# Moving scans, row spreads and conversions in the first stage of an eight-layer kernel, and placing unread matrix products in three pauses

## The chip, the cores and the metric

The kernel runs on one core of a Trainium2 chip. The metric is the device time of one execution in microseconds (us); less is better. The core's engines are TensorE (PE in the profile; its weight loads are PEld), VectorE (DVE), ScalarE (ACT), GpSimd (POOL) and SyncE (SP), which here only starts transfers. Each engine works through its own instructions in program order and waits on counting semaphores that the others raise.

## The reference

An activation `x` of 32 sequences x 64 tokens x 128 features (float32) goes through eight layers, each of the form `x = x + f(layernorm(x))`. Only the first two, the seventh and the eighth are touched by the change.

```python
# layer 1: gated linear attention (mLSTM) in matrix form, 4 heads of 32
log_fg = log_sigmoid(fg);  cs = cumsum(log_fg)               # fg, ig: gates from [q, k, v]
log_D = cs - shift(cs).T + ig.T, causal;  m = max(log_D, axis=-1)
C = (q @ k.T / sqrt(32)) * exp(log_D - m)
h = C / (max(|sum(C)|, exp(-m)) + 1e-8) @ v                  # k = v = ctx
out = layernorm_per_head(h) * (1 + out_w)
# layer 2: mixture of 8 experts (128 -> 256 -> 128, GELU), the top 2 chosen by a router
# layer 7: attention with 16 heads of 8;   layer 8: a quantised MLP (128 -> 512 -> 128)
```

Layers 3 to 6 are an attention with length mask, a second mixture, a decoder block with two masked attentions, and a ternary product.

## The kernel before

All weights and activations stay in SBUF. The 2048 tokens form 16 tiles of 128 tokens; two tiles are a pair, and every stage goes through the 8 pairs (PAIRS = 8, PT = 256 tokens). The order of work on each engine is written out by hand, engine by engine. Every product that TensorE puts into a PSUM bank raises `banks_filled`; `act_emptied` and `dve_emptied` count the banks that ScalarE and VectorE have read, and a bank is filled again when the count says so.

**The opening.** `first_vector` takes the statistics of all tiles, normalises pair after pair (`apply(p)`), and TensorE transposes each pair and multiplies the gate weights (`gates(p)` in `first_tensor`). The 16 tiles are two halves of four pairs, f = 0 and 1. A half's gate rows come out of its last `gates` product; ScalarE takes them over (`gates_taken_by`), VectorE takes magnitudes (`magnitudes`), ScalarE an exponential and a logarithm (`logarithms_by`), and VectorE's `scans(f)` makes the running sums, the running maxima (`g_made`), a right operand from them (`rhs_made`) and the row maxima (`m_made`). In `first_vector` all of `scans(0)` stands ahead of `apply(7)`, the last normalisation.

**The first stage's loop** (`lstm_tensor`, `lstm_scalar`, `lstm_vector`, `lstm_pool`). For pair p TensorE makes `values(p)`, `exponents(p)` (the decay matrix's exponent, from left operands that POOL writes in `spread(p)` and the right operand of `scans`), `products(p)` (queries times keys) and `heads(p)`; it works one pair ahead. `values`, `exponents` and `products` of p + 1 are made in pass p, then `heads(p)`. At p = 0 and p = 2 TensorE first waits for `m_made` 1 and 2, because row maxima of a half are transposed there. ScalarE makes `decay(p)` (an exponential) and stages queries (`queries(p)`). VectorE multiplies both (`decayed(p)`), then in pass p: `sums(p)` (row sums and variances), `residual(p - 1)`, `scale(p)` once POOL has taken the power -1/2, `decayed(p + 2)`, `ending(p - 1)` (the next layer's norm). POOL's pass is the power, the root of the norm, and the weighting by `out_w`. Before the loop VectorE's `converts()` turns integer inputs into floats and compares 128x2048 positions with the lengths (`neg_len`); `masks()` in pass 0 and a conversion in pass 6 scale `neg_len` and `neg_mask`, of 128x2048 elements each. Both masks are read in later layers only.

**The mixture** (`moe`). For each pair TensorE makes a routing product, 8 products `up0` to `up7` with `down0` to `down3` between them, ScalarE the GELU, VectorE the weighting of each `down` (`combine`, L1093). TensorE transposes the last pairs of the stage before between `up` products: pair 5 ahead of the route, pair 6 after `up1`, pair 7 after `down2`. VectorE's work of pair p + 1 begins with the sort of the routing (L1030) and the sum over experts.

**Layer 7** (`att3_tensor`, `att3_scalar`): in a pass, ScalarE's order is exponential of tile 0, two copies, the two halves of the transposed probabilities of tile 0 (`store_probs`), exponential of tile 1 (`soft_exp`), and so on. **Layer 8** (`hid3_tensor`): TensorE spreads the largest magnitude, issues two products that nothing reads (`keep_busy`, 128x128 by 128x512 each), then the first MLP product.

## Time and profile before

| what | us |
|---|---|
| median of 3 runs (1127.64 to 1130.52) | 1129.52 |
| the profiled execution, as a run | 1129.02 |
| its span, first to last instruction | 1127.3 |
| TensorE busy in the span | 996.3 (88%) |
| VectorE busy | 789.1 (70%) |
| ScalarE busy | 554.7 (49%) |
| GpSimd busy | 235.5 (21%) |

All times in views are us from the span's start unless marked ns. The profiled execution lies 1.7 us above its span. The page's row of granted clock shows TensorE at 0.967 of full speed over the whole span; the clock has two levels, 1.2 and 2.4 GHz (0.50 and 1.00 in the views).

### The profile page before, as it was taken

To read this page: it belongs to the slowest core of one execution; us is meant where nothing else is said; L and a number is where in the kernel's file an instruction comes from. 1 tells how busy PE (TensorE), PEld (TensorE's weight loads), DVE (VectorE), ACT (ScalarE), POOL (GpSimd) and SP (SyncE) were. 2 spreads that over 40 slices of the span, in tenths; PEclk is the share of its full clock that TensorE was granted. 3 is DMA by queue.
4 is the path that set the end of the run, shared out by engine and by line. 5 is a ranking of instruction groups with operands and counts; after the bars stand their busy time and mean duration, and the time that the engine had idled before them with its cause. 6 is when DMAs were issued, how large, how long until landed. Compare 5 with 4: busy or idle time off the path is not lost.

```text
span 1127.3 us, 33269 instructions
## 1 busy us (share of the span) xinstructions
PE 996.3 (88%) x12391; PEld 799.7 (71%) x12391; DVE 789.1 (70%) x1896; ACT 554.7 (49%) x1066; POOL 235.5 (21%) x247
## 2 busy tenths in 40 slices
PE   3869999988999997899979999988999988888877
PEld 3658888866777775788858877767778776556536
DVE  6676667487777776556397577657777678887777
ACT  1344334644565553343355655545566553445533
POOL 4563212122222220332010000000000002235300
PEclk9689999998999998999999999999999999999979
DMA  9300000000000000000000000000000000000001
GB/s 360 147 2 1 0 0 0 1 1 2 1 0 0 0 0 1 1 1 1 1 2 1 0 0 0 1 2 2 0 0 0 1 2 1 1 1 0 1 1 38
DMA packets 5925, 16.21 MB, mean 14 GB/s; under 512 B 729, under 2 KB 4962, under 8 KB 5218
## 3 DMA queue, kind: packets, MB, share of 16 engines
q1 hardware_dynamic: 5858, 15.29, 3.5%
q8 instruction: 46, 0.75, 0.3%
q14 instruction: 21, 0.17, 0.0%
HBM read 14.24 MB, written 1.05 MB: 14 GB/s over the span
## 4 chain that ended last, share of the span: by engine, by line
PE 57%; DVE 14%; issue 13%; DVEq 8%; ACT 3%; POOL 2%; DMA 0%; POOLq 0%; ACTq 0%
PE banks L1800 9%; PE banks L1873 5%; PE banks L1845 5%; PE banks L1507 4%; PE banks L1833 3%; PE banks L975 3%; PE banks L1202 3%; PE banks L1861 2%; PE banks L1550 2%; PE banks L1422 2%; PE banks L1624 2%; PE banks L1537 1%; PE banks L965 1%; PE banks L2337 1%; PE banks L1590 1%
## 5 line engine op out<-in xcount | busy, mean ns | idle before, releaser
L1808 ACT ACTIVATE work<-banks 128x512 f32<-128x512 f32 x128 | 74.9, 600 | 70.8 <-PE banks L1800 70.8
L363 POOL TENSOR_TENSOR rstd<-var,nhalf 128x2 f32<-128x2 f32 x64 | 45.6, 712 | 296.5 <-DVE var L334 289.3
L1403 ACT ACTIVATE work<-work 128x1024 f32<-128x1024 f32 x64 | 68.0, 1062 | 43.9 <-DVEq L1399 26.5
L1800 PE MATMUL banks<-xT_all,weights 128*128 (+1 forms) x384 | 86.2, 380 | 2.3 <-ACT work L1922 1.6
L1956 DVE TENSOR_TENSOR work<-banks,neg_mask 128x512 f32<-128x512 f32 x64 | 40.8, 685 | 63.2 <-PE banks L1833 61.9
L1800 PEld LDWEIGHTS banks<-xT_all,weights 128*128 128x128 f32 x384 | 71.5, 190 | 13.7 <-ACT work L1922 2.4
L1013 ACT ACTIVATE work<-banks,weights 128x256 f32<-128x256 f32 x128 | 53.6, 472 | 56.2 <-PE banks L965 55.4
L1429 ACT ACTIVATE work<-banks 128x512 f32<-128x512 f32 x128 | 67.5, 605 | 14.8 <-PE banks L1422 7.7
L1873 PEld LDWEIGHTS banks<-weights,work 128*128 128x128 f32 x512 | 58.4, 191 | 14.9 <-ACT work L1922 14.9
L975 PE MATMUL banks<-weights,work 128*128 128x128 f32 x512 | 63.1, 276 | 5.4 <-DVE work L1093 5.0
L975 PEld LDWEIGHTS banks<-weights,work 128*128 128x128 f32 x512 | 60.9, 191 | 9.5 <-ACT work L1013 8.1
L1916 ACT ACTIVATE work<-banks 128x512 f32<-128x512 f32 x64 | 34.7, 595 | 59.8 <-PE banks L1861 59.7
L1873 PE MATMUL banks<-weights,work 128*128 128x128 f32 x512 | 60.8, 276 | 3.7 <-ACT work L1922 3.7
L387 ACT ACTIVATE xT_all<-banks 128x256 f32 (+1 forms) x64 | 25.2, 394 | 78.2 <-PE banks L374 78.2
L965 PE MATMUL banks<-xs,weights 128*128 128x256 f32 x256 | 62.2, 390 | 0.0
L1413 DVE TENSOR_TENSOR work<-work,small 128x1024 f32<-128x1024 f32 x48 | 59.0, 1230 | 3.6
L1409 DVE TENSOR_REDUCE small<-work 128x16 f32<-128x1024 f32 x48 | 58.2, 1212 | 0.0
L1422 PE MATMUL banks<-ident,work 128*128 128x128 f32 x384 | 48.8, 281 | 8.9 <-DVE work L1413 8.2
L1727 DVE TENSOR_TENSOR work<-banks,work 128x512 f32<-128x512 f32 x64 | 39.7, 683 | 21.3 <-PE banks L1537 21.3
L1422 PEld LDWEIGHTS banks<-ident,work 128*128 128x128 f32 x384 | 44.1, 144 | 14.6 <-DVE work L1413 9.6
L965 PEld LDWEIGHTS banks<-xs,weights 128*128 128x128 f32 x256 | 47.9, 195 | 5.7
L1766 POOL TENSOR_TENSOR weights<-work 128x512 f32<-128x512 f32 x28 | 42.6, 1524 | 43.5 <-ACT work L1665 43.5
(348 smaller groups left out, 2288.2 us busy)
## 6 DMA issues: line engine op xcount, KB each, us to landing
weights<-wpack SPq DMA_DIRECT2D x1, 5381.5 KB, 32.1
weights<-wpack SPq DMA_DIRECT2D x1, 2060.0 KB, 12.8
weights<-wpack SPq DMA_DIRECT2D x1, 2049.0 KB, 17.2
weights<-wpack SPq DMA_DIRECT2D x1, 1160.5 KB, 19.5
x_all<-x_in SPq DMA_DIRECT2D x2, 512.0 KB, 4.9
ctxT_all<-ctxT_in SPq DMA_DIRECT2D x1, 1024.0 KB, 6.3
out<-x_all SPq DMA_DIRECT2D x8, 128.0 KB, 1.8
rows<-rows_in SPq DMA_DIRECT2D x1, 832.0 KB
```

The lines of the kernel that those rows point to most:

```text
L965: ins = pe.matmul(bk[:, c * PT:(c + 1) * PT], upw[:, 2 * j + c, :], xs[:], start=True, stop=True)
L975: ins = pe.matmul(bk[:, (2 * u + e) * D:(2 * u + e + 1) * D], hT[:, k, u * P:(u + 1) * P], dnw[:, k, :], start=(c == 0), stop=(c == 1))
L1013: ins = act.activation(hT[:, 2 * j + c, :], bank(ring.bank(name))[:, c * PT:(c + 1) * PT], ACT.Gelu, bias=w("m0_upb")[:, 2 * j + c:2 * j + ...
L1403: act.activation(sm[:, u, :], sm[:, u, :], ACT.Exp, scale=scale).then_inc(h["exp"].sem, 1)
L1409: v.reduce_sum(rs[:, u, :], every, AX)
L1413: v.tensor_tensor(every, every, rs[:, u, :, None].to_broadcast([P, 16, S]), ALU.mult) \
L1422: ins = pe.transpose(bank(s.bank(name))[:, c * P:(c + 1) * P], sm[:, u, 512 * half + c * P:512 * half + (c + 1) * P], ident[:])
L1429: act.activation(pT[:, u, 4 * half:4 * half + 4, :].rearrange("p c t -> p (c t)"), bank(s.bank(f"p{u}{half}")), ACT.Copy).then_inc(act_emp ...
L1800: ins = pe.matmul(bank(ring.bank(f"qk{c}"))[:, j * PT:(j + 1) * PT], wt[:, 2 * (c % 4) + j, :], cols(src, p), start=True, stop=True)
L1808: act.activation(dst.rearrange("p c t -> p (c t)"), bank(ring.bank(f"qk{c}")), ACT.Copy) \
L1845: pe.matmul(bank(ring.bank(f"v{c}")), vsrc[:, u * P:(u + 1) * P], wv[:, 4 * n:4 * n + 4, :].rearrange("p c f -> p (c f)"), start=True, sto ...
L1873: ins = pe.matmul(ybank[:, u, :], oT[:, u, c, :], wo[:, c, :], start=(c == 0), stop=(c == 7))
```

## The change

Seven edits. (1) `scans(f)` is cut into `forget_sums(f)` and `running_maxima(f)`, moved out of `first_vector`; `apply(7)` now stands between the two for half 0. `magnitudes(1)`, `forget_sums(1)` and `running_maxima(1)` move into `lstm_vector`, the last of them into pass 0, behind `decayed(2)`. (2) ScalarE does `decay(0)` ahead of the second half's logarithms, and takes over `queries(1)` from POOL. (3) POOL's `spread(4)` to `spread(7)` move into passes 0 and 1 and `constants()` into pass 2. (4) The conversions move into the mixture: `converts()` behind the weighting of `down1` of pair 0, both mask scalings (`masks()`) behind the whole weighting of pair 0. (5) Unread products: four in the first stage's last pass, ahead of the transposition of pair 5; two at the end of layer 7; three instead of two in layer 8. (6) In layer 7 the second half of tile 0's probabilities is stored behind the exponential of tile 1. (7) POOL takes a power of two columns as its third piece of work, ahead of the other memsets.

```diff
...
+        def forget_sums(v, f):
...
+            v.tensor_tensor(ig, ig, lf, ALU.add)
+            v.drain()
+
+        def running_maxima(v, f):
+
+            here = slice(P * f, P * f + P)
+            v.tensor_tensor(lstm_g[:, here], lstm_ig[:, here], lstm_cs[:, here], ALU.subtract).then_inc(g_made, 1)
...
+            v.tensor_tensor_scan(lstm_G[:, here], restart_neg[0:64, here], lstm_g[:, here], -NEG, ALU.add, ALU.max)
...
+            v.tensor_tensor(lstm_rhs[32:64, f, :, :, :],
...
+                .then_inc(rhs_made, 1)
+            v.tensor_tensor(lstm_m[0:32, here], lstm_cs[0:32, here], lstm_G[0:32, here], ALU.add) \
+                .then_inc(m_made, 1)
...
-            magnitudes(0)
+            magnitudes(v, 0)
             apply(6)
-            scans(0)
+            forget_sums(v, 0)
             apply(7)
-            magnitudes(1)
-            scans(1)
+            running_maxima(v, 0)
...
+
+        def keep_busy(pe, k, n):
+
+            for _ in range(n):
+                pe.matmul(bank(k), ident[:], ctxT_all[:, 0:2 * PT], start=True, stop=True)
...
                 heads(p)
+                if p == PAIRS - 1:
+                    pe.wait_ge(*s.emptied(0, f"n{p - 2}"))
+                    keep_busy(pe, s.bank(f"n{p - 2}"), 4)
                 if p >= 2:
                     turn_normed(pe, g_of(s, p) - 1)
...
             values(0)
+            decay(0)
             logarithms_by(act, 1)
-            decay(0)
+            act.wait_ge(selectors_made, 1)
+            queries(1)
             maxima(0)
...
-            def masks():
-
-                v.tensor_scalar(neg_len[:], neg_len[:], -NEG, None, ALU.mult)
-                v.drain().then_inc(converted, 1)
...
+            magnitudes(v, 1)
             decayed(0)
-            converts()
+            forget_sums(v, 1)
+            v.wait_ge(rest_in, 96)
+            v.tensor_scalar(lstm_ow.rearrange("p (u d) -> p u d", u=2), row("out_w"), 1.0, None, ALU.add) \
+                .then_inc(ow_made, 1)
             decayed(1)
...
                 sums(p)
                 if p >= 1:
                     residual(p - 1)
-                else:
-                    masks()
                 scale(p)
                 if p + 2 < PAIRS:
                     decayed(p + 2)
-                elif p + 2 == PAIRS:
-                    v.tensor_scalar(neg_mask[:], mask_u8, -NEG, None, ALU.mult)
+                if p == 0:
+                    running_maxima(v, 1)
                 if p >= 1:
                     ending(p - 1)
...
             selectors(0, 0, 4)
             queries(0)
             spread(0)
-            queries(1)
             spread(1)
-            constants()
             selectors(0, 4, 8)
+            spread(2)
+            spread(3)
             selectors(1, 0, 8)
-            for p in range(2, PAIRS):
-                spread(p)
             g.wait_ge(ow_made, 1)
...
+                if p < 2:
+                    spread(2 * p + 4)
+                    spread(2 * p + 5)
+                if p == 2:
+                    constants()
...
+                def converts():
+
+                    v.tensor_copy(lensf[:], lens_i)
+                    v.tensor_copy(ternw[:], tern_i)
+                    v.drain()
+                    v.tensor_scalar(ternw[:], ternw[:], -1.0, None, ALU.add)
+                    v.wait_ge(consts_made, 1)
+                    v.reduce_sum(headmask8[:], headmask[:].rearrange("p (g j) -> p j g", j=8), AX)
+                    v.tensor_tensor(neg_len[:].rearrange("p (b k) -> p b k", k=S),
+                                    iseq[:, None, :].to_broadcast([P, B, S]),
+                                    lensf[:, :, None].to_broadcast([P, B, S]), ALU.is_ge)

+                def masks():
+
+                    v.tensor_scalar(neg_len[:], neg_len[:], -NEG, None, ALU.mult)
+                    v.tensor_scalar(neg_mask[:], mask_u8, -NEG, None, ALU.mult)
+                    v.drain().then_inc(converted, 1)
...
                         ins.then_inc(dve_emptied, 1)
+                        if ring is s.body and isinstance(p, int) and j == 1:
+                            converts()
                     v.drain()
...
                 combine(s.body, 0, 0)
+                masks()
                 prog[att1][5](v)
...
                     turn_normed(pe, g_of(s, p))
                     heads_turned(ring, i, "o_last")
                     result(p)
+                    keep_busy(pe, 5, 2)
...
-                store_probs(act, ring, i, 0)
+                store_probs(act, ring, i, 0, halves=(0,))
                 soft_exp(act, p, 1, 8.0 ** -0.5, h3)
+                store_probs(act, ring, i, 0, halves=(1,))
                 if turn:
                     store_turned(act, g_of(s, p) - 1, p - 2)
                 store_probs(act, ring, i, 1)
...
-            keep_busy(pe, 5, 2)
+            keep_busy(pe, 5, 3)
...
-            g.memset(ident[:], 0.0)
             g.memset(nhalf[:], -0.5)
             g.memset(euler[:], 2.718281828459045)
+            g.drain()
+            g.tensor_tensor(iota8[:, 0:2], euler[:, 0:2], nhalf[:, 0:2], ALU.pow)
+            g.memset(ident[:], 0.0)
             g.memset(headmask[:], 1.0)
...
```

The moved functions are unchanged in what they compute, except that `out_w`'s addition, formerly the first line of `converts()`, stands by itself in `lstm_vector`.

## Rows read from the trace of the kernel before

**Rows 1.** Chain of waits, 0 to 130 us (start, us, what, count).

```profile
18.33 0.89 PE banks L592 x8
...
27.82 3.43 PE banks L592 x16
```

**Rows 2.** VectorE's timeline, 20 to 60 us (start, us, line, operation, count [idle before]).

```profile
23.22 0.28 DVE L528 TENSOR_TENSOR work<-work 64x128 f32<-64x128 f32 x1
...
24.54 1.40 DVE L532 TENSOR_TENSOR work<-work,neg_hsel 32x512 f32<-32x512 f32 x1
...
26.49 0.58 DVE L477 TENSOR_SCALAR xr<-x_all,small 128x128 f32<-128x128 f32 x2
...
35.83 0.97 DVE L532 TENSOR_TENSOR work<-work,neg_hsel 32x512 f32<-32x512 f32 x1
...
38.80 2.28 DVE L813 TENSOR_TENSOR neg_len<-iseq,lensf 128x2048 f32<-128x2048 f32 x1
...
41.91 0.17 DVE L771 TENSOR_TENSOR small<-small 128x8 f32<-128x8 f32 x1 [0.16 <-issue]
...
47.37 0.17 DVE L771 TENSOR_TENSOR small<-small 128x8 f32<-128x8 f32 x1 [0.17 <-issue]
...
53.22 0.17 DVE L771 TENSOR_TENSOR small<-small 128x8 f32<-128x8 f32 x1 [0.84 <-ACT small L740]
```

**Rows 3.** Granted clock by stretch: from:to, length, busy PE, PEld, DVE, ACT, POOL, PEclk.

```profile
24.30:27.70 3.40, 0.57 (x3) 0.57 (x4) 2.66 (x5) 0.00 (x0) 2.72 (x7) 0.57 1.23 528
...
38.00:55.00 17.00, 16.14 (x163) 12.00 (x165) 12.11 (x40) 5.99 (x17) 6.49 (x7) 0.51 0.01 3
```

**Rows 4.** ScalarE's timeline, 30 to 40 us: a pair of query copies.

```profile
36.40 0.91 ACT L714 ACTIVATE work<-xT_all,qmask 128x256 f32<-128x256 f32 x2 [0.17 <-PEq L643]
```

**Rows 5.** TensorE's timeline, 30 to 86 us.

```profile
34.50 1.08 PE L654 MATMUL banks<-work 128*64 128x256 f32 x8
35.51 0.67 PE L638 MATMUL banks<-work,ctxT_all 64*64 64x128 f32 x16
...
46.14 0.31 PE L683 MATMUL banks<-ident,work 32*128 32x32 f32 x1
...
50.98 1.92 PE L668 MATMUL banks<-work 64*64 64x33 f32 x32 [0.41 <-DVE work L787]
...
61.46 1.12 PE L668 MATMUL banks<-work 64*64 64x33 f32 x32 [0.32 <-issue]
...
82.10 3.76 PE L965 MATMUL banks<-xs,weights 128*128 128x256 f32 x8
85.90 0.57 PE L374 MATMUL banks<-ident,xn 128*128 128x128 f32 x2
```

**Rows 6.** VectorE's timeline, 78 to 103 us.

```profile
78.49 1.23 DVE L831 TENSOR_SCALAR neg_mask<-work 128x2048 f32<-128x2048 uint8 x1
...
97.69 0.76 DVE L1093 TENSOR_TENSOR work<-banks,small 128x256 f32<-128x256 f32 x2 [3.40 <-PE banks L975]
...
102.02 0.17 DVE L1030 COPY small<-banks 128x16 f32<-128x16 f32 x1 [0.18 <-PE banks L965]
```

**Rows 7.** GpSimd's timeline, 0 to 13 us: the first two powers.

```profile
10.36 2.06 POOL L2818 TENSOR_TENSOR small<-small,nhalf 128x4 f32<-128x4 f32 x2 [9.04 <-DVE small L467]
```

**Rows 8.** ScalarE's timeline, 1020 to 1090 us: layer 7, passes 3 and 7; layer 8.

```profile
1025.55 1.08 ACT L1429 ACTIVATE work<-banks 128x512 f32<-128x512 f32 x2
1026.50 1.08 ACT L1403 ACTIVATE work<-work 128x1024 f32<-128x1024 f32 x1
...
1069.56 1.06 ACT L1403 ACTIVATE work<-work 128x1024 f32<-128x1024 f32 x1 [1.10 <-DVEq L1399]
...
1089.73 0.69 ACT L2581 ACTIVATE work<-banks,weights 128x512 f32<-128x512 f32 x1 [6.27 <-PE banks L2570]
```

**Rows 9.** TensorE's timeline, 1020 to 1090 us: layer 7, pass 3; layer 8's unread products.

```profile
1027.86 1.09 PE L2337 MATMUL banks<-ident,work 128*128 128x128 f32 x8 [0.51 <-ACT work L1403]
...
1084.21 3.78 PE L2078 MATMUL banks<-ctxT_all,ident 128*128 128x512 f32 x4
```

More of the change, by code:

```diff
@@ L1424, in probs_turned, with store_probs @@
                 ins.then_inc(banks_filled, 1)
-        def store_probs(act, s, i, u, pT=pT):
-            for half in range(2):
+        def store_probs(act, s, i, u, pT=pT, halves=(0, 1)):
+            for half in halves:
                 act.wait_ge(banks_filled, s.filled(i, f"p{u}{half}"))
```

59 lines of the change are left out of this document (17 added, 42 removed).

## The prediction

> **What bounds the kernel now.** I read the chain of waits first: up to about 100 us it hops between all engines, then follows TensorE and VectorE in the mixture. Six of the seven edits lie before 103 us, so I went through each engine's timeline there, then through layers 7 and 8, which two edits touch, and took the granted clock by stretch last.
>
> In the opening the second half of the gates is late because of an order: VectorE starts the running maxima of half 0 at 23.22, and `apply(7)` comes after them at 26.49 [rows 2]. TensorE meanwhile has nothing, the clock falls (0.57 granted over 24.3 to 27.7) [rows 3], and the last 16 gate products take 3.43 us at the low clock, up to 31.25, where eight at the full clock took 0.89 [rows 1]. From there the chain runs through the second half's scans, the 128x2048 comparison of 2.28 us on VectorE, and into the loop. I mark a pass by S(p), the start of `sums(p)`: S(0) = 41.91, S(1) = 47.37, S(2) = 53.22 [rows 2]. S(2) waited for TensorE, which ran at the low clock from 38 to 55 (0.51) [rows 3]. In the mixture's beginning the point that counts is the transposition of pair 6 at 85.90: it follows directly on two `up` products at the low clock (3.76 for 8 matmuls) [rows 5], and VectorE gets there at the same moment.
>
> **Opening: apply(7) ahead of the maxima.** `apply(7)` moves from 26.49 to 23.22 and ends (0.58) at 23.8. TensorE transposes at 23.9, so its idle stretch shrinks to some 0.4 us. I take it that the clock stays high: then 0.45 for the transposition and 2 x 0.89 = 1.78 for the gates [rows 1], end at 26.1 instead of 31.25. The other bound is the low clock: 31.25 - 3.27 = 28.0.
> The maxima of half 0 take 26.49 - 23.22 = 3.27, from 23.8 to 27.05; `rhs_made` comes some 0.6 earlier, at 26.5. That is just when TensorE has made `values(0)`: `exponents(0)` 1.08 and `products(0)` 0.67 [rows 5] end near 28.3.
>
> **To S(0).** ScalarE's `decay(0)` is a pass over 128x512, at most 0.6 (two take 1.08) [rows 8], over at about 28.4. Behind it the logarithms of half 1 (two passes over 64x128; I allow 0.7), 29.1; `queries(1)` 0.91 [rows 4], 30.05. This is a new wait: `products(1)` stands ahead of `heads(0)` on TensorE and now hangs on ScalarE. `products(1)` 0.67 and its drain, 31.1; `heads(0)` 1.12 at the full clock [rows 5], 32.2; ScalarE's row sums, and S(0) = 32.5. VectorE meanwhile does `decayed(0)`, `forget_sums(1)`, `out_w` and `decayed(1)` inside this chain, since the comparison is gone. Before 41.91: **-9.4**.
>
> **Pass 0 carries the second maxima.** They stand between `decayed(2)` and `sums(1)`, on the path: S(1) - S(0) was 5.46; `masks()` cost nothing in it, as VectorE was waiting for the power. Now come 3.27 at most, and 0.43 less if the right operand takes 0.97 as for half 1 instead of 1.40 as for half 0 [rows 2]. POOL's `spread(4)` and `spread(5)` run beside it, so I take 3.2: S(1) = 32.5 + 5.46 + 3.2 = 41.15, **-6.2**.
> The Trainium skill (SBUF — State Buffer, section "Who interferes with whom") says that VectorE and GpSimd share one pair of ports as an exclusive lock, so that an instruction with two SBUF inputs waits until a GpSimd instruction that reads SBUF is over. By it the contended row of 1.40 is the normal one here, and the sum would be 0.1 us longer; the two rows agree with that.
>
> **Pass 2 waits for TensorE.** `heads(1)` is over by about 36; then TensorE waits for `m_made` 2, new in this place, until 41.0. Behind that wait stand the transposition of the maxima, `values(3)`, `exponents(3)`, `products(3)` and `heads(2)`, and ScalarE and VectorE wait for these. After five idle microseconds I expect the low clock: the same sequence took 52.90 - 46.14 = 6.76 there [rows 5], so `heads(2)` ends at 47.8 and S(2) = 48.1, **-5.1**. At the full clock TensorE would be done in time and S(2) = 41.15 + 5.46 = 46.6, -6.6.
> POOL's spreads 6 and 7 in pass 1 and `constants()` in pass 2 fall into its waits for VectorE: 0. In later passes nothing else changes, so -5.1 is carried to pass 6.
>
> **Conversions.** `neg_mask` (1.23) leaves pass 6, where it stood between `scale` and the next `sums` [rows 6]: -1.2, and up to -1.8 since POOL's weighting and VectorE's norm beside it ran slow; I take **-1.5**. In the mixture `converts()` goes behind `down1`, where VectorE idles 3.40 us until `down2` [rows 6]; it needs 2.28 plus about 0.7 of small pieces, so it costs 0, and without that cover its whole 3 us. `masks()` goes behind `down3`. There VectorE is not waiting: the sort of pair 1 at 102.02 began 0.18 us after the work before it, and everything of pair 1 (sum over experts, weights, `combine`, for which TensorE waits) is behind it. Two passes of the size of `neg_mask`, 2 x 1.23 = **+2.45**. Bounds 0 (if pair 1 had slack) and 2.7.
>
> **Unread products in the first stage.** Four of them follow `heads(7)`. At the full clock each takes half of 3.78 / 2 = 1.89 [rows 9], together 3.8. They keep the clock up for the route and the first `up`s, but these then wait for VectorE's pair 6, which TensorE already met on time [rows 5]: -0.1. If the clock falls all the same, in that wait, `up2` to `down1` cost up to 1.7 more.
>
> **The early power.** The first two powers start at 10.36 though the variances were there before [rows 7]. If an early power moves that start, TensorE still waits for VectorE's gate spreading: -0.1. If it doesn't, the identity is behind one more power of half of 2.06: +1.0 at most. I take -0.1.
>
> **Layer 7.** In passes 1 to 6 the exponential of tile 1 starts behind two stores (1025.55, then 1026.50), and TensorE waits 0.51 for it [rows 8, 9]. With one store ahead it can start up to 0.48 earlier; VectorE's argument may cap that, so 0.4 x 6 = 2.4. In pass 7 the exponential waits 1.10 for VectorE [rows 8], the second half now waits with it, and TensorE's first heads wait for that half: +0.6. Together **-1.8**, between 0 and -2.4.
>
> **Layer 8.** Two products now fill the pause behind the last result, 3.8 at most, about as long as the pause. If they raise the clock, the three next take 3 x 0.95 = 2.84 instead of 3.78, and the first MLP product some 0.9 less until the GELU at 1089.73 [rows 8, 9]: **-1.8**. If the clock stays low, the third costs +1.9.
>
> **Sum.** -0.1 - 5.1 - 1.5 + 2.45 - 0.1 - 1.8 - 1.8 = -7.95. Against the profiled execution's own 1129.02 that is 1121.1; its span of 1127.3 becomes 1119.4. The median of the runs is 0.5 above that execution, so I say 1121.2.
>
> **Rivals.**
> *Full clock in pass 2* (-1.5, and a little at the mixture's start): 1119.5. For it: `values` and `exponents` come early in the burst. Against: 17 us of such work stayed low [rows 3].
> *The clock falls at 24 us as before.* Gates end at 28.0, and values, exponents and products run low: S(0) is some 3.4 later, all else shifts: 1124.5. For it: 24.3 to 27.7 before [rows 3], and TensorE has a second small gap there. Against: it now has work in that stretch.
> *The gain is taken back:* the clock falls at 24 us and again in the mixture's first pair (+1.7) or in pass 3 (+1.4): 1126 to 1127, no change.
> *Slower: TensorE keeps the low clock through the loop.* Place: the five-microsecond wait for `m_made` 2. Price: a pass at the low clock is 6.76 and a pair of transpositions, 7.1, against some 5.3 for VectorE's; `heads(2)` at 47.8, `heads(6)` 28.4 later at 76.2, `heads(7)` at 78.8, four unread products at 1.89 each at 86.4, then transposition, route and two `up`s of 3.76 end at 91.4, not 85.9: +5.5, +2.45 for the masks, -3.6 for layers 7 and 8: 1133.4. It decides once four of the six passes are low. The Trainium skill (TensorE: Matmul & The Clock Gate, "HAM oscillation — how this bites in real kernels") describes a loop in which every wait costs the clock anew; by it this would be the case, 1133. Against it, the trace before left the low level at 55 us in the same loop.
>
> **How the numbers follow.** A measurement of this kernel tells about 0.3% (3.4 us) from no change: the bound is 1126.1. Chances: forecast 0.50, full clock in pass 2 0.15, clock falling at 24 us 0.18, taken back 0.12, slower 0.05. The first three are faster (0.83). The range from 1117.5 (every open term at its better bound but one) to 1125.5 (clock falling at 24 us, and a microsecond) holds these three nearly whole; the forecast's own range is 1119 to 1123.
>
> **What would show it.** Right: `apply(7)` near 23.2, gates over near 26, S(0) near 32.5, S(1) near 41, S(2) near 48; the sort of pair 1 right behind the two mask scalings; exponentials of tile 1 0.4 earlier against the first store; three unread products in 2.9 us in layer 8. Wrong: granted clock of 0.5 between 24 and 28 us, `products(1)` waiting for ScalarE well beyond 30 us, the comparison reaching past `down2`, or a loop in which `sums` wait for TensorE in every pass.

## The result and the profile after

The changed kernel takes 1127.22 us in the median (20 runs, 1122.84 to 1130.06), the kernel before 1130.01 (20 runs): a ratio of 0.9973, 95% interval [0.9963, 0.9983], or some 3.0 us faster. The forecast was 1121.2, with a range of 1117.5 to 1125.5. The direction is right, but only about a third of the forecast gain came. The profiled execution took 1126.02 (span 1124.3), 3.0 less than the one of before.

GpSimd's timeline of the changed kernel, the opening (start, duration; in brackets the idle time ahead and what ended it):

```profile
10.86 0.73 POOL L2842 TENSOR_TENSOR iota<-euler,nhalf 128x2 f32<-128x2 f32 x1 [9.89 <-issue]
11.56 0.20 POOL L2843 MEMSET ident<- 128x128 f32 x1
12.12 1.99 POOL L2836 TENSOR_TENSOR small<-small,nhalf 128x4 f32<-128x4 f32 x2
14.08 0.70 POOL L2851 TENSOR_SCALAR_AFFINE_SELECT ident<-ident 128x128 f32<-128x128 f32 x1
```

The early power is asked for behind two memsets that are over by 1.0, and begins at 10.86: about when the first roots began before [rows 7]. So the start did not move. The memsets, the roots (12.12 instead of 10.36) and the identity now queue behind it. Over all the profiles below the first power begins at 9.95 to 11.63 in the seven with the early power (mean 10.57) and at 10.08 to 10.80 in the seven without it (mean 10.40).

VectorE's timeline, opening and loop, then the mixture's beginning:

```profile
25.12 0.60 DVE L511 TENSOR_SCALAR xr<-x_all,small 128x128 f32<-128x128 f32 x2
25.64 0.28 DVE L478 TENSOR_TENSOR work<-work 64x128 f32<-64x128 f32 x1
...
34.70 0.17 DVE L781 TENSOR_TENSOR small<-small 128x8 f32<-128x8 f32 x1 [0.16 <-issue]
...
41.80 0.17 DVE L781 TENSOR_TENSOR small<-small 128x8 f32<-128x8 f32 x1 [0.16 <-issue]
...
48.14 0.17 DVE L781 TENSOR_TENSOR small<-small 128x8 f32<-128x8 f32 x1 [0.16 <-ACT small L755]
...
90.33 2.28 DVE L1086 TENSOR_TENSOR neg_len<-iseq,lensf 128x2048 f32<-128x2048 f32 x1
93.25 0.76 DVE L1111 TENSOR_TENSOR work<-banks,small 128x256 f32<-128x256 f32 x2 [0.64 <-PE banks L975]
...
96.33 1.23 DVE L1092 TENSOR_SCALAR neg_len<-neg_len 128x2048 f32<-128x2048 f32 x1
97.47 1.22 DVE L1093 TENSOR_SCALAR neg_mask<-work 128x2048 f32<-128x2048 uint8 x1
...
100.07 0.17 DVE L1030 COPY small<-banks 128x16 f32<-128x16 f32 x1 [0.18 <-issue]
```

`apply(7)` (L511 at 25.12) stands ahead of the maxima. S(0), S(1), S(2) are 34.70, 41.80, 48.14, where before they were 41.91, 47.37, 53.22 [rows 2]. The comparison at 90.33 ends ahead of `down2` (which is still waited for, 0.64): hidden. The two scalings at 96.33 and 97.47 are not: between them and the sort of pair 1, at 100.07 (102.02 before [rows 6]), stand only small preparations without a wait of over 0.2.

TensorE's timeline in the loop, at the mixture's beginning, in its pair 1, and near 900 us:

```profile
41.70 0.31 PE L693 MATMUL banks<-ident,work 32*128 32x32 f32 x1 [3.85 <-DVE work L487]
...
71.00 3.70 PE L621 MATMUL banks<-ctxT_all,ident 128*128 128x512 f32 x8
...
79.89 0.44 PE L374 MATMUL banks<-ident,xn 128*128 128x128 f32 x2 [2.43 <-DVE xn L341]
80.17 2.90 PE L965 MATMUL banks<-xs,weights 128*128 128x256 f32 x8
82.86 2.65 PE L975 MATMUL banks<-weights,work 128*128 128x128 f32 x16
...
111.45 3.65 PE L975 MATMUL banks<-weights,work 128*128 128x128 f32 x16 [4.25 <-DVE work L1111]
...
896.35 2.38 PE L1854 MATMUL banks<-work 64*64 64x64 f32 x128 [1.07 <-ACT work L1450]
900.37 2.28 PE L1882 MATMUL banks<-work 64*64 64x64 f32 x125 [1.65 <-issue]
904.05 0.33 PE L1882 MATMUL banks<-work 64*64 64x64 f32 x3 [1.40 <-issue]
```

Three things to see. The unread products (71.00) run at the full clock, but behind the pause of 2.43 us for pair 6 the next products take 2.90 and 2.65, where 1.89 and 1.95 are their times at the full clock: the clock is low. In pair 1 TensorE waits 4.25 us behind VectorE's scalings, and the clock is low again (3.65 for 16 matmuls). And near 900 us, in an attention layer that the change does not touch, TensorE twice waits for nothing that the profile shows ("issue"), 1.65 + 1.40; the kernel before has one such wait there, of 1.13.

TensorE's windows (length, busy time, granted clock, DMA share, GB/s) show where the clock is low, the last two rows being layer 7's first passes and layer 8:

```profile
20.00:35.00 15.00, 13.35 (x154) 1.00 1.05 450
35.00:50.00 15.00, 10.19 (x135) 0.77 0.17 71
50.00:70.00 20.00, 15.96 (x238) 0.83 0.01 2
70.00:95.00 25.00, 21.98 (x147) 0.93 0.00 1
95.00:125.00 30.00, 25.75 (x158) 0.94 0.00 1
995.00:1010.00 15.00, 12.21 (x165) 0.89 0.01 1
1070.00:1110.00 40.00, 32.33 (x174) 1.00 0.02 5
```

The opening keeps the full clock, as forecast; where 24.3 to 27.7 was at 0.57 before [rows 3], 20 to 35 is at 1.00. In layer 7 and at the end:

```profile
1068.28 1.06 ACT L1424 ACTIVATE work<-work 128x1024 f32<-128x1024 f32 x1 [1.59 <-DVEq L1420]
1069.25 0.58 ACT L1450 ACTIVATE work<-banks 128x512 f32<-128x512 f32 x1
...
1086.83 0.69 ACT L2599 ACTIVATE work<-banks,weights 128x512 f32<-128x512 f32 x1 [4.56 <-PE banks L2588]
```

These are ScalarE's rows: the last pass's exponential waits 1.59 (1.10 before [rows 8]) and the second half's store stands behind it; the first GELU comes at 1086.83 (1089.73 before).

For all kernels I use distances between starts of VectorE's statistics (BATCH_NORM_STATS2), which every layer ends a pair with. Columns: A, start of pair 0's in the first stage; B, on to pair 5's; C, on to pair 0's of the mixture; D, on to pair 1's; F, the attention's pass that holds the waits at 900 us; G, six passes of layer 7; H, its last; T, from there to the end of the span. All in us. "Issue" is the sum of TensorE's waits of that name over 0.5 us between 125 and 1000 us. All come from one profiled execution each; the ratio to before, with its 95% interval, is from 5 to 20 runs.

| kernel | A | B | C | D | F | G | H | T | issue | ratio to before |
|---|---|---|---|---|---|---|---|---|---|---|
| before | 49.01 | 27.45 | 31.72 | 17.01 | 22.68 | 65.81 | 8.01 | 48.35 | 11.3 | |
| changed | 43.43 | 28.04 | 34.76 | 18.82 | 24.65 | 63.51 | 8.35 | 46.29 | 12.5 | 0.9973 [0.9963, 0.9983] |
| changed, again | 45.02 | 28.05 | 33.04 | 18.51 | 24.66 | 63.50 | 8.70 | 47.75 | 14.0 | 0.9981 [0.9968, 0.9994] |
| no early power | 42.09 | 30.60 | 33.06 | 18.58 | 24.38 | 63.51 | 8.19 | 46.26 | 12.8 | 0.9979 [0.9959, 0.9998] |
| masks covered | 44.64 | 27.58 | 30.93 | 17.00 | 24.11 | 63.35 | 8.61 | 47.80 | 16.0 | 0.9948 [0.9927, 0.9969] |
| before + layer 7's order | 48.19 | 27.19 | 32.04 | 17.00 | 22.58 | 63.55 | 8.44 | 47.80 | 11.0 | 0.9992 [0.9972, 1.0012] |
| before + layer 8's products | 48.75 | 27.67 | 31.59 | 17.01 | 22.68 | 65.49 | 7.29 | 49.23 | 13.4 | 0.9997 [0.9979, 1.0014] |
| no unread products in stage 1 | 42.66 | 28.00 | 33.60 | 19.49 | 22.58 | 63.32 | 8.60 | 47.82 | 10.9 | 0.9973 [0.9952, 0.9995] |
| late transposition | 43.38 | 30.64 | 33.05 | 18.63 | 24.33 | 63.48 | 8.19 | 46.26 | 9.5 | 0.9970 [0.9954, 0.9987] |
| two products in the pause of pair 6 | 42.75 | 30.59 | 33.59 | 20.00 | 22.60 | 63.43 | 8.95 | 46.22 | 9.7 | 0.9942 [0.9918, 0.9965] |
| together | 41.18 | 28.87 | 30.75 | 17.00 | 24.08 | 63.48 | 7.81 | 47.76 | 9.5 | 0.9927 [0.9905, 0.9950] |
| three products in the loop's pause | 42.31 | 27.32 | 33.05 | 19.90 | 22.87 | 63.46 | 8.53 | 48.64 | 10.7 | 0.9945 [0.9930, 0.9961] |
| all pauses filled | 41.85 | 27.27 | 30.67 | 17.01 | 22.68 | 63.33 | 7.29 | 46.69 | 9.0 | 0.9869 [0.9849, 0.9889] |
| before + stage 1's products | 49.86 | 27.33 | 33.26 | 17.00 | 24.11 | 65.77 | 7.29 | 47.82 | 15.2 | 1.0007 [0.9996, 1.0019] |

Changed less before: A -5.58, B +0.59, C +3.04, D +1.81, F +1.97, G -2.30, H +0.34, T -2.06; these sum to -2.2, and the other 0.8 of the span's 3.0 lies between the columns, in layers that the change leaves alone. In the repetition the same differences are A -3.99, B +0.60, C +1.32, D +1.50, F +1.98, G -2.31, H +0.69, T -0.60: the losses in D and F come in both, those in C and the gains in A and T differ by 1.5 to 1.7.

### The profile page after: what moved, and what is told of

Its sections match the earlier page's. It is cut to its first block, busy times and chain, and to the rows that moved or that the text cites. A ratio compares the mean times of both kernels' runs of the same rounds, so it can differ in the third digit from the quotient of the medians.

```text
span 1124.3 us, 33301 instructions
## 1 busy us (share of the span) xinstructions
PE 992.3 (88%) x12405; PEld 795.7 (71%) x12405; DVE 790.2 (70%) x1896; ACT 556.5 (49%) x1068; POOL 234.7 (21%) x247
## 4 chain that ended last, share of the span: by engine, by line
PE 57%; DVE 15%; issue 13%; DVEq 9%; ACT 3%; POOL 2%; POOLq 1%; ACTq 0%
PE banks L1821 9%; PE banks L1894 5%; PE banks L1866 5%; PE banks L1528 4%; PE banks L975 3%; PE banks L1854 3%; PE banks L1223 3%; PE banks L1571 2%; PE banks L1882 2%; PE banks L1443 2%; PE banks L1645 2%; PE banks L1558 1%; DVE xn L341 1%; PE banks L1611 1%; DVEq L1981 1%
## 5 line engine op out<-in xcount | busy, mean ns | idle before, releaser
L975 PE MATMUL banks<-weights,work 128*128 128x128 f32 x512 | 65.4, 282 | 8.1 <-DVE work L1111 7.7
L975 PEld LDWEIGHTS banks<-weights,work 128*128 128x128 f32 x512 | 63.3, 198 | 12.4 <-ACT work L1013 6.2
L1894 PEld LDWEIGHTS banks<-weights,work 128*128 128x128 f32 x512 | 58.4, 191 | 14.7 <-ACT work L1943 14.7
L1894 PE MATMUL banks<-weights,work 128*128 128x128 f32 x512 | 60.8, 276 | 3.6 <-ACT work L1943 3.6
```

The lines of the kernel that those rows point to most:

```text
L975: ins = pe.matmul(bk[:, (2 * u + e) * D:(2 * u + e + 1) * D], hT[:, k, u * P:(u + 1) * P], dnw[:, k, :], start=(c == 0), stop=(c == 1))
L1894: ins = pe.matmul(ybank[:, u, :], oT[:, u, c, :], wo[:, c, :], start=(c == 0), stop=(c == 7))
```

## The experiments

**The changed kernel without its early power**

```diff
-            g.tensor_tensor(iota8[:, 0:2], euler[:, 0:2], nhalf[:, 0:2], ALU.pow)
```

with the memsets in the old order.

> The changed kernel without the early power: GpSimd begins with the memsets in the old order, and its first power is again that of the first roots. Theory A (the first power cannot begin before about 10.4 us, whoever asks for it, so the early one only pushes the memsets, the roots and the identity behind it): the first roots begin at 10.4 again and not at 12.1, the opening ends 1.8 us earlier, S(0) near 32.9 instead of 34.7, and the kernel is 1.5 to 2 us faster than the changed one, 1125.4. Rival B (the early power did bring the later powers forward; the first roots were late for another cause): the first roots come later than 12.1, and the kernel is 0.5 to 1 us slower than the changed one. Rival C (the shift of the whole beginning moves the stretches of low clock, which give it back): first roots at 10.4, but the total within 0.5 us of the changed one.

1126.98 us, 0.9979 [0.9959, 0.9998]. GpSimd's timeline:

```profile
10.53 2.05 POOL L2836 TENSOR_TENSOR small<-small,nhalf 128x4 f32<-128x4 f32 x2 [9.19 <-DVE small L501]
```

The place is as theory A says: first roots 1.6 earlier, and column A shorter by 1.3 (S(0) at 33.35). The whole time doesn't differ from the changed kernel by what can be measured (C). In the profiled execution the loop ran at the low clock from 38.8 to 62.7, and B is 2.6 longer.

**The changed kernel with the masks covered**

```diff
+                else:
+                    v.tensor_scalar(neg_mask[:], mask_u8, -NEG, None, ALU.mult)
                 scale(p)
...
+                            if ring is s.body and isinstance(p, int):
+                                masks()
                             continue
```

where `masks()` holds only the scaling of `neg_len`, behind the `combT` copy.

> The changed kernel with both scalings of masks() put where VectorE waits anyway: that of neg_mask in pass 0 of the first stage, in the wait for GpSimd's power (1.81 us idle), that of neg_len behind the combT copy of the mixture's first pair (1.15 us idle ahead of down3). Theory A (the 2.45 us of masks() stand on the path, and the TensorE pause of 4.25 us that they cause in pair 1 is what lets the clock fall at 111 us): the sort of pair 1 begins 2.3 us earlier, TensorE's pause there is near 2, no low clock between 111 and 115, and pair 1 ends some 4 us earlier; the kernel 3 to 4 us faster than the changed one, 1123 to 1124. Rival B (the clock falls there whatever the pause): only 2.3 us, 1125. Rival C (the earlier work is given back, as VectorE's scaling in pass 0 delays scale(0) and the one before down3 delays down3): under 1 us.

1123.52 us, 0.9948 [0.9927, 0.9969]: theory A. TensorE in pair 1 waits 1.66 instead of 4.25, and the same 16 matmuls run at the full clock:

```profile
108.18 2.05 PE L977 MATMUL banks<-weights,work 128*128 128x128 f32 x16 [1.66 <-DVE work L1114]
```

C falls to 30.93 and D to 17.00, the time of before. So the scalings cost twice: 2.45 us of VectorE, and 1.5 to 3.0 more in D, through TensorE's pause and the clock (D is 18.5 to 20.0 in all seven profiles with the scalings on the path, 17.0 in all seven without). The excess follows the low stretch at 107 to 118 us: 1.5 to 1.8 in the four profiles where it lasts 3.4, 2.5 to 3.0 in the three where it lasts 6.8. One price came back with the scaling in pass 0: beside it GpSimd's power takes 2.48 instead of the 1.64 of the changed kernel, and the pass 7.95 instead of 7.10. The kernel before had paid the same, with `masks()` in that place (GpSimd's timeline, this kernel and before):

```profile
36.43 2.48 POOL L900 TENSOR_TENSOR small<-small,nhalf 128x8 f32<-128x8 f32 x1 [3.03 <-DVE small L789]
```

```profile
43.29 2.50 POOL L903 TENSOR_TENSOR small<-small,nhalf 128x8 f32<-128x8 f32 x1 [5.23 <-DVE small L779]
```

**Layer 7's order alone, on the kernel before**

```diff
-                store_probs(act, ring, i, 0)
+                store_probs(act, ring, i, 0, halves=(0,))
                 soft_exp(act, p, 1, 8.0 ** -0.5, h3)
+                store_probs(act, ring, i, 0, halves=(1,))
```

> The kernel before with the change's order of stores in layer 7 alone (one half of tile 0's probabilities stored ahead of the exponential of tile 1, the other behind it). Theory A (six passes gain 0.3 to 0.48 each, the last loses 1.06, since its first heads wait for the second half, which waits for the exponential): minus 1.9 and plus 1.1, 0.8 us faster than the kernel before; with the low clock in its first two passes that the changed kernel showed at 1002 to 1006 (plus 1.5), 0.6 us slower. Rival B (the clock stretch in layer 7 belongs to what ran ahead of the layer and not to the new order): the low clock stays where it was before (994 to 998) and the gain is 0.8. Rival C (the store order makes no difference by itself): passes of 10.9 as before.

1128.46 us, 0.9992 [0.9972, 1.0012]: in the whole time not to be told from no change. By the columns it is theory A: G is 2.26 shorter (0.38 a pass), H 0.43 longer; against a last pass at the full clock with the old order (7.29, next experiment) it is 1.15 longer. A stretch of low clock lay at 1003.7 to 1007.2, near that of the changed kernel (1002.5 to 1005.9); but the kernel before has one of the same length at 994.2, and the repetition of the changed kernel none, so the new order is not what brings it.

**Layer 8's products alone, on the kernel before**

```diff
                     result(p)
+                    keep_busy(pe, 5, 2)
...
-            keep_busy(pe, 5, 2)
+            keep_busy(pe, 5, 3)
```

> The kernel before with two unread products behind the last result of layer 7 and three instead of two ahead of layer 8's first product. Theory A (these products keep the clock up from the last result on, so the low stretch of 1076 to 1090 is gone): the first MLP products and the GELU behind them begin 1.5 to 2 us earlier, the whole end 2 to 2.8 us earlier; 2 to 2.8 us faster than the kernel before. Rival B (the end gains only since layer 7's last pass and its clock were already changed): low clock still at 1076 to 1090, and the third product adds up to 1.9 us: slower by 0 to 2 us.

1127.97 us, 0.9997 [0.9979, 1.0014]: no change that can be measured, and by the trace rival B. TensorE's timeline:

```profile
1077.27 1.88 PE L2078 MATMUL banks<-ctxT_all,ident 128*128 128x512 f32 x4
1081.40 0.41 PE L374 MATMUL banks<-ident,xn 128*128 128x128 f32 x2 [2.25 <-DVE xn L341]
...
1083.21 5.49 PE L2078 MATMUL banks<-ctxT_all,ident 128*128 128x512 f32 x6
```

The two products run at the full clock, yet in the pause behind them it falls, and the three cost 5.49. In the changed kernel's first profile the three ran at the full clock, in its repetition not:

```profile
1082.96 2.84 PE L621 MATMUL banks<-ctxT_all,ident 128*128 128x512 f32 x6
```

```profile
1084.11 4.24 PE L621 MATMUL banks<-ctxT_all,ident 128*128 128x512 f32 x6
```

T goes with this. Of the eleven profiles with these products, the three take 2.84 in five, where T is 46.22 to 46.69 (mean 46.3); they take 4.24 to 5.49 in six, where T is 47.75 to 49.23 (mean 48.2). Without the products T is 47.80 to 48.35 (three profiles, mean 48.0). So the forecast's 1.8 is there when the clock is up, and nothing when it is not: 0.7 in the mean of the eleven.

**The changed kernel without the four unread products of the first stage**

```diff
-                    keep_busy(pe, s.bank(f"n{p - 2}"), 4)
```

> The changed kernel without the four unread products behind heads(7) in the first stage; nothing else. Theory A (instruction fetch: these products, eight matmuls in the trace, push TensorE's later program on by eight, and with that the place in the attention layer near 900 us where TensorE waits for nothing that the profile shows): the single wait of about 1.1 us behind the first 7 of the 64x64 products of the kernel before comes back in place of the two that add up to 2.5 to 3.05 in the changed kernel and in both of its variants so far, which is 1.4 to 1.9 us from there on. Rival B (those waits come from the state of the transfers at that time and not from the program's layout): two waits of 2.5 to 3 us together remain. For the stage itself: the products hid the stretch up to 75 us and left the low clock to the pause of pair 6 (80.6 to 84.0, 1.6 us); without them the low clock should come in the earlier pause of 3.9 us and the transposition of pair 6, the two first ups and down0 run low: 1 to 2 us slower at the combine of down3, or the same if the clock falls at 80 anyway. In sum within 1 us of the changed kernel, 1126 to 1127.5.

1126.63 us, 0.9973 [0.9952, 0.9995]. Near 900 us TensorE is as in the kernel before:

```profile
897.72 0.34 PE L1879 MATMUL banks<-work 64*64 64x64 f32 x7
898.92 2.19 PE L1879 MATMUL banks<-work 64*64 64x64 f32 x121 [0.86 <-issue]
```

F falls by 2.1 to 22.58: theory A. In the stage the clock was low from 73.3 to 80.2 and, in pair 1, 107.5 to 114.3: D is 0.7 longer, C lies between those of the changed kernel's two profiles. In the whole there is no difference from the changed kernel, so what F gains is not shown in the whole time.

**The same four products on the kernel before**

```diff
+                if p == PAIRS - 1:
+                    pe.wait_ge(*s.emptied(0, f"n{p - 2}"))
+                    keep_busy(pe, s.bank(f"n{p - 2}"), 4)
```

> The kernel before with the four unread products behind heads(7) of the first stage and nothing else. Theory A (their eight matmuls push TensorE's later program on, and so lay bare a second wait for instructions in the 64x64 products near 900 us): the wait there is split as in the changed kernel, one ahead of the 64x64 products and one behind 125 of them, 2.5 to 3 us together instead of 1.1. The stage itself: the products fill the wait ahead of pair 6's transposition or lengthen it by up to 1 us. In the whole 1 to 2.5 us slower than the kernel before, 1130.5 to 1132. Rival B (the second wait comes with another edit of the change): one wait of 1.1 behind the first 7 products, and the time of the kernel before within 1 us.

1130.47 us, 1.0007 [0.9996, 1.0019]. The two waits are there:

```profile
903.93 2.28 PE L1864 MATMUL banks<-work 64*64 64x64 f32 x125 [1.38 <-issue]
907.33 0.33 PE L1864 MATMUL banks<-work 64*64 64x64 f32 x3 [1.12 <-issue]
```

Theory A by the trace (F 24.11, +1.4); the whole time rises by 0.8, under the 1 to 2.5 expected and not clear of no change.

What stays fixed is a count. Counted from the start of the trace, the later of the two waits stands behind TensorE's 10715th matmul in all ten profiles that have it, whichever products were added ahead of it, and the earlier one behind the 10589th or 10590th in all eleven that have it. An added product pushes the code past these places. In the kernel before the later place falls behind the 128 products, where no such wait shows.

**The transposition of the second half's maxima in pass 3**

```diff
-                if p in (0, 2):
-                    f = p // 2
+                if p in (0, 3):
+                    f = p // 3
```

with ScalarE's `maxima(1)` moved likewise, and two waits that keep its bank's users apart.

> The changed kernel with the transposition of the second half's maxima (the wait for m_made 2 on TensorE, and ScalarE's exponential of it) moved from pass 2 to pass 3 of the first stage's loop; its first reader is sums(4). Theory A (TensorE's wait of 3.85 us for VectorE in front of values(3) is what drops the clock at 40 us and makes S(2) late): the wait is gone, TensorE goes on with values(3) near 38, S(2) minus S(1) falls from 6.34 to about 5.3, S(2) near 47.1 instead of 48.1, no low clock between 40 and 47, and in the loop no pass of 6.7; 1 to 1.5 us faster at the transposition of pair 6. Rival B (the clock falls anyway, since TensorE does little per pass in this stage): the low stretch is still there a few us later and S(2) gains under 0.3. In the whole time 1 us faster than the changed kernel by A, the same by B.

1126.53 us, 0.9970 [0.9954, 0.9987]: rival B as to the clock and the whole time. TensorE's next wait takes the place of the one removed, and is longer:

```profile
47.20 0.69 PE L374 MATMUL banks<-ident,xn 128*128 128x128 f32 x2 [5.71 <-DVE xn L341]
...
53.11 1.92 PE L678 MATMUL banks<-work 64*64 64x33 f32 x32 [0.32 <-issue]
```

S(2) came 0.8 earlier (47.30), most of what theory A expected; but the low clock ran from 43.7 to 64.2, and the next pass took 8.04 instead of 5.17.

**Two more products in the pause of pair 6**

```diff
         def lstm_tensor_late(pe):
+            keep_busy(pe, 6, 2)
```

> The changed kernel with two more unread products between the mixture's second up and the transposition of pair 6, in the wait of 2.43 us that the changed kernel has there. Theory A (the clock fell at 80.6 because of that wait): no low stretch between 80 and 84, third and fourth up 1.9 instead of 2.9 and down0 1.95 instead of 2.65, the combine of down3 1.6 us earlier. Rival B (the clock falls because of the pauses ahead of it, in the loop): low clock still between 77 and 85, and the products at the low clock last 1.9 more than the pause: the combine up to 1.4 us later. The two products also move TensorE's later program by four matmuls; if that sets the wait near 900 us, it moves by as many matmuls there. In the whole 1.5 us faster than the changed kernel by A.

1124.62 us, 0.9942 [0.9918, 0.9965], by the ratios 3.5 to 4.4 us less than the changed kernel's two sets, more than theory A's 1.5. No low clock at 80 to 84, as in A, but the loop ran low from 39.6 to 63.4 in this execution. F is 22.60, so part of the gain is the place of the wait near 900.

**Five things together**: no early power, the late transposition, `neg_mask` scaled behind `down0` and `neg_len` behind `combT`, and in layer 7's last pass the old order.

```diff
+                        if ring is s.body and isinstance(p, int) and j == 0:
+                            v.tensor_scalar(neg_mask[:], mask_u8, -NEG, None, ALU.mult)
...
+                store_probs(act, ring, i, 0, halves=(0, 1) if ring is s.epi else (0,))
```

> The changed kernel with five things together: no early power; the transposition of the second half's maxima in pass 3; the scaling of neg_mask behind down0 of the mixture's first pair (VectorE idle 2.3 us) and that of neg_len behind its combT copy; and in the last pass of layer 7 both halves stored ahead of the exponential, as before. Theory A (each of these is a loss that the measurements named, and they add up): minus 1.4 (roots), minus 1.0 (S(2)), minus 3.1 to 4.9 up to the end of pair 1 of the mixture with the clock high there, and minus 0.5 to 1 in the last pass of layer 7: 1119 to 1121, 8 to 10 us faster than the kernel before. Rival B (what is gained in the opening is given back by the clock, which falls in the next pause instead): only masks and layer 7 remain, 1122.5.

1121.46 us (7 runs), 0.9927 [0.9905, 0.9950]: between theory A's 1121 and rival B's 1122.5, and not decided between them. Its profiled execution was its fastest, 5.4 under its median, so its columns flatter it.

**The changed kernel again, not altered**

> The changed kernel once more, not altered. Theory A (where the clock falls in the first stage and the mixture's first pairs is partly the single execution's, since variants that are identical up to there fell at other places): the same marks as in its first profile within 0.3 us up to S(0) near 34.7, but at least one of the low stretches of that profile (40 to 47, 54 to 57, 64 to 67, 81 to 84, 111 to 115) missing, longer or elsewhere, so that pair 6 and the combine of down3 stand 1 us or more away from 79.9 and 95.5. Rival B (the stretches are the kernel's own): all of them within 1 us of their places. The two waits near 900 us (2.5 to 3.05 together), the 2.45 us of masks() and the layer 7 passes of 10.52 stay by both.

1127.51 us, 0.9981 [0.9968, 0.9994]. Theory A as to the clock; but the opening, which A took to be the same within 0.3, was not: GpSimd's first power began at 11.63, and S(0) and all marks to 66 us were 1.6 to 2.1 later. In the loop the low stretches are 42.5 to 52.7 and 66.4 to 69.8, and there is none at 54 or at 81. Behind the same wait the third and fourth `up` now ran at the full clock:

```profile
81.48 0.44 PE L374 MATMUL banks<-ident,xn 128*128 128x128 f32 x2 [2.42 <-DVE xn L341]
81.75 1.89 PE L965 MATMUL banks<-xs,weights 128*128 128x256 f32 x8
```

So the fall behind the pause of pair 6 belongs to one execution and not to every one; that at 111 us came in both, and so did the two waits near 900 (here 1.37 and 1.67).

**Three products in the loop's pause**

```diff
+                    if f:
+                        pe.wait_ge(em_made, 1)
+                        keep_busy(pe, 7, 3)
                     pe.wait_ge(m_made, f + 1)
```

> The changed kernel with three unread products on TensorE in front of its wait for m_made 2 in the first stage's loop, 2.8 us at the full clock in a wait of 3.85. Theory A (that pause is what brings the low clock into the loop, where passes then take 6.7 instead of 5.3): no low stretch between 38 and 50, values(3), exponents(3) and products(3) in 2.4 instead of 4.3 us, S(2) minus S(1) near 5.4 instead of 6.34, no pass of 6.7 behind it, the transposition of pair 6 near 78.5 or earlier instead of 79.9; 1 to 3 us faster than the changed kernel. Rival B (the stage as a whole gives TensorE too little work, and the clock falls in a later pass whatever this pause is): a low stretch begins between 45 and 60, and pair 6 stands at 79 to 83. The three products are six more matmuls of program: the waits near 900 move by six matmuls.

1123.69 us, 0.9945 [0.9930, 0.9961]; 5 runs.

```profile
36.66 2.84 PE L621 MATMUL banks<-ctxT_all,ident 128*128 128x512 f32 x6
40.57 0.24 PE L696 MATMUL banks<-ident,work 32*128 32x32 f32 x1 [1.06 <-DVE work L487]
...
897.84 2.17 PE L1885 MATMUL banks<-work 64*64 64x64 f32 x119
901.38 0.35 PE L1885 MATMUL banks<-work 64*64 64x64 f32 x9 [1.37 <-issue]
```

Theory A in the pause itself: no low clock until 52, pair 6 at 78.05. Two short low stretches (52 to 56, 62 to 66) did come, as rival B says, but column B is the shorter for all that (27.32). The wait near 900 moved from behind 125 products to behind 119: six matmuls added, six places.

**All pauses filled**: no early power, the masks covered as in the five things together, layer 7's last pass as before, three products in the loop's pause and two in that of pair 6.

> The changed kernel without the early power, with the two scalings of the masks in VectorE's waits of the mixture's first pair, with the last pass of layer 7 in the old order, and with unread products in both pauses of TensorE: three ahead of m_made 2, two ahead of the transposition of pair 6 (the transposition of the maxima stays in pass 2). Theory A (pauses cost clock, and filled ones don't): no low clock from 20 us to the end of the mixture's first pairs, the combine of down3 near 91 instead of 95.5, and the whole at 1118 to 1120.5, faster than the combination without these products (1121.5). Rival B (the clock in the stage is not set by these pauses): 1121 to 1123.

1113.91 us (5 runs, 1112.16 to 1118.7), 0.9869 [0.9849, 0.9889]: the fastest, 14.8 us under the kernel before, and better than theory A's 1118 to 1120.5. The granted clock over the span is 0.986, where the changed kernel's two profiles have 0.980 and 0.976 and the kernel before 0.967. S(0), S(1), S(2) are 33.11, 40.21, 45.77, so pass 1 takes 5.56 instead of 6.34, and the combine of down3 starts at 91.51. TensorE's windows and its row near 900:

```profile
70.00:95.00 25.00, 23.88 (x138) 1.00 0.00 1
95.00:125.00 30.00, 27.59 (x192) 1.00 0.00 1
```

```profile
890.76 0.45 PE L1888 MATMUL banks<-work 64*64 64x64 f32 x13 [1.14 <-issue]
```

A miss in it: two low stretches in the loop (46.0 to 49.5, 56.3 to 59.7), where none was expected. Why it gains more than theory A is not accounted for in full; its "issue" waits are the fewest (9.0), and one wait of 1.14 near 900 is what is left of 3.05.

## Why the prediction missed

Four terms of the sum failed. `masks()` was priced at VectorE's 2.45 alone, where the pause that it makes on TensorE cost 1.5 to 1.8 more; the unread products of the first stage were priced in their own stage alone, where a wait near 900 us cost 2.0 more; layer 8's 1.8 came only in executions where the clock stayed up; and the early power cost some 1.3 instead of gaining 0.1. The sum itself is off by 0.4: -7.95 from the median of 1129.52 is 1121.6 and not 1121.2.

- **The early power** (-0.1, bound +1.0): the step failed. The first power starts at 10.08 to 10.80 where the roots ask for it from 6.7 on, and at 9.95 to 11.63 where it is asked for by 1.0: the time of asking sets nothing that can be seen. The roots begin 1.26 behind the early power, 1.4 later in the mean than without it, and column A is 1.3 longer. The bound put down half a root's 2.06; the memsets that stand between the power and the roots were not in it. What holds the start was not found. The Trainium skill (GPSIMD Engine Reference, section 2.1 Instruction dispatch) says that the first call to freshly loaded code pays about 6 us; an estimate from it would have the early power at 7 us, and the measurement decides against that.
- **Opening and loop** (-5.1 at pass 2): S(2) is 5.08 earlier than before. That it agrees so closely is luck, as the terms in it were off both ways. S(0) came at 34.70 instead of 32.5: the gates ran at the full clock, as forecast, but ended at 28.0 instead of 26.1, since `apply(7)` came 1.9 later, behind the late roots. Pass 0 then took 7.10 instead of the 8.65 put down. The maxima took 2.59 in it (39.05 to 41.64) instead of 3.2: the right operand's row was 0.97, with a GpSimd product beside it, and 1.40 was not the normal one. And the 5.46 of the pass before was not free of `masks()`: the power beside that scaling took 2.50, and 1.64 without it, so "`masks()` cost nothing in it" was wrong by some 0.85. The new wait for `m_made` 2 (3.85 instead of about five) and the low clock behind it are where they were put. Three products in that wait bring the rival of a full clock in pass 2, as far as S(2) goes.
- **Conversions** (-1.5, 0 and +2.45): right as to VectorE, mis-sized as to what follows. The step priced `masks()` at its own 2.45, since "everything of pair 1" is behind it, but not the pause that it makes on TensorE: 4.25 us, and the clock falls in it, which is D's +1.8 and +1.5. Covered, the kernel is 2.8 to 3.7 us faster than the changed one (0.9948 against its 0.9973 and 0.9981).
- **Unread products** (-0.1, up to +1.7): the bound was real, but not sure. The fall in the pause of pair 6 came in one of two executions of the same kernel. What the prediction missed altogether is their second effect: eight matmuls more in TensorE's program lay bare a second wait in a layer 800 us later, +1.4 to +2.1 in F. Removing them removes it, adding them to the kernel before makes it, and more products move it one place each: behind 125, 121, 119 and 115 products with 0, 4, 6 and 10 matmuls more than in the changed kernel. The changed kernel's waits without a named cause at 716.2, 738.0, 765.7 and 769.6 us, in code without a branch between them, lie 511, 769 and 256 of TensorE's recorded instructions apart (matmuls, weight loads, register and semaphore instructions); those at 900.4 and 904.1 lie 253 apart. The Trainium skill (Runtime: NRT & Kernel Launch, section "Instruction fetch mechanics") says that an engine's instructions are refilled in blocks of 256 and that crossing the end of a block is mostly hidden. These distances, near one, two or three times 256, agree with the blocks; hidden the wait is not, with 128 products in 2.38 us. That it is instruction fetch is the reading of these places: the profile names no cause.
- **Layer 7** (-1.8): six passes gave 2.3 (2.4 was put down), the last lost 0.9 to 1.7 against the 7.29 of a last pass at the full clock in the old order, where 0.6 was put down.
- **Layer 8** (-1.8): -1.7 in the five profiles in which the three products took 2.84, +0.2 in the six in which they took 4.24 to 5.49, both against the mean of 48.0 without them. The step said "if they raise the clock" and then took that for sure; the two products do not always keep the clock up over the time that VectorE still needs.
- **The rivals.** The measured time lies next to "the gain is taken back" (1126 to 1127, 0.12), but not for its reason: the clock did not fall at 24 us. Its second condition, a fall in the mixture's first pair, came in one of the two executions. The slower rival was 0.05; its mechanism is real. In three of the kernels (no early power, late transposition, two products) the loop ran at the low clock for 20 to 24 us, over some three passes, and lost 2.6 in B. It did not last the four passes that decide.

Added up for the first profiled execution, measured less forecast: A and B together -4.99 against -5.2, that is +0.2; C +3.04 against +0.85 (-1.5 + 2.45 - 0.1), +2.2, of which 1.7 is the clock behind the pause of pair 6; D +1.8, forecast as nothing; F +2.0, likewise; G and H -0.2; T -0.3; the layers between the columns -0.8. The sum, +4.9, is the distance between -7.95 and -3.0. In the repetition D and F stay (+1.5 and +2.0), C is +0.5 over its forecast, A and B +1.8 and T +1.2. What misses in both is D and F, which were not in the sum; A, C and T move with the execution. These losses don't show in full when taken back singly: without the power or without the unread products the ratio stayed where it was, while what they gave in their own columns went elsewhere, and differences of 2 us between two such sets are within their intervals.

## What to carry to other kernels

Price a step that moves onto one engine's path also by the pause that it makes on TensorE behind it, and by the clock that may fall in that pause: putting the scalings where VectorE waits anyway, dropping the early power, the old order in layer 7's last pass and filling TensorE's pauses with unread products together took the gain from 3 to 15 us. Every instruction added to an engine's program moves the later ones, and where very short products follow one another a wait can come to light far away; compare the waits without a named cause in untouched layers before explaining a small gain. A stretch of low clock in one profile is not yet a property of the kernel: look at a second profile, or at variants that share the stretch.

## What was not expected of the hardware

- GpSimd's first power begins 9.95 to 11.63 us into the span in all fourteen profiles, asked for at 1.0 or at 6.7.
- A power on GpSimd took 2.48 and 2.50 instead of 1.64 with a 128x2048 scaling on VectorE beside it.
- At the low clock TensorE worked without a pause of over 0.5 us from 45 to 61 us (the kernel without the early power) and the clock stayed low; high at the start, with pauses of 1.4 to 1.6 us in three passes, it stayed high for most of the loop (three products in the loop's pause).
- TensorE's later wait without a named cause near 900 us stands behind its 10715th matmul in all ten profiles that show it, with 0 to 10 matmuls more ahead of it than in the changed kernel.
